# Turns moved into the product banks of a powered-attention stage, and the first steps of the ternary FFN laid out anew

## The diff under test

Keys turned and rows turned back leave the ring: before the ternary steps they use `ps_num` and `ps_den` in turn, claimed once the product before has been read, and the next product waits for the keys to be read. `TURN` places two channel blocks in the first product of a round. The rows turned back follow the values of the next round. Layernorm rows x3 (rounds 0 to 2) and x4 (rounds 0 to 2) go to ScalarE, with a shift made on VectorE; x4 rows of rounds 0 and 1 stood on GpSimd. The four weight loads get four buffers. Division and split of the last product stand before quotients 2 and 3, a query block before the last quarter of the projection. The ternary steps' numbers are laid out anew.

```diff
-        w_raw = [res[:, 0], res[:, 1]]
+        w_raw = [res[:, 0], res[:, 1], zT[:].rearrange("p c b q -> p c (b q)"), vT[:].rearrange("p c b q -> p c (b q)")]
+        shift3, shift4 = sb("d_shift3", [P, TB]), sb("d_shift4", [P, TB])
...
-        TURN = ((0,), (1, 2), (3,), ())
+        TURN = ((0, 1), (2,), (3,), ())
...
+        side = [use for r in range(TG - 1) for use in [("kx", r, c) for c in range(KT)] + [("zn", r, i) for i in range(TB) if r + 2 < TG]]
...
         def bank(*use):
+            if use in side_place:
+                return (ps_num, ps_den)[use[2] % 2]
...
         def claim(pe, *use):
+            if use in side_place:
+                kind, r, i = use
+                products = (r + 2) * KT if kind == "zn" else (r + 1) * KT + [i in cs for cs in TURN].index(True)
+                pe.wait_ge(S["o_read" if i % 2 == 0 else "excess_ready"], products)
+                if kind == "zn" and i >= 2:
+                    pe.wait_ge(S["zn_read"], r * TB + i - 1)
+                elif kind == "kx" and r and i < 2:
+                    pe.wait_ge(S["zn_read"], r * TB)
+                return
...
             for c in (K, O):
-                sp.wait_ge(S["w_split"], (c - 1) * KT)
-                sp.dma_start(w_raw[c % 2], w_dram[c]).then_inc(w_loaded[c % 2], 16)
+                sp.dma_start(w_raw[c], w_dram[c]).then_inc(w_loaded[c], 16)
...
+            def x3_row(t, i):
+                act.wait_ge(S["shift3_ready"], t + 1)
+                act.activation(res[:, t % 2, i], res[:, t % 2, i], ACT.Identity, bias=shift3[:, i:i + 1], scale=ln3.rstd[:, i:i + 1]).then_inc(S["x3_ready"], 1)
+
+            def x4_row(r, i):
+                act.wait_ge(S["shift4_ready"], r + 1)
+                act.activation(res[:, r % 2, i], res[:, r % 2, i], ACT.Identity, bias=shift4[:, i:i + 1], scale=ln4.rstd[:, i:i + 1]).then_inc(S["x4_ready"], 1)
...
+            def shifts(ln, shift, ready, n):
+
+                dve.wait_ge(ln.rstd_ready, n + 1)
+                dve.scalar_tensor_tensor(shift[:], ln.moments[:, :, 0], -1.0, ln.rstd[:], ALU.mult, ALU.mult).then_inc(ready, 1)
...
-            for c in (Q, K):
-                fold(c)
-                w_lows(c)
-            w_lows(O)
+            for c in (Q, K):
+                fold(c)
+            for c in (Q, K, O):
+                w_lows(c)
...
                 if more:
                     xT_lows(t + 1, range(KT))
-                if recur:
-                    quotient(r, 2)
-                divide(t, 3)
-                if recur:
-                    quotient(r, 3)
-                oT_lows(t, 3)
+                divide(t, 3)
+                oT_lows(t, 3)
+                if more and recur:
+                    quotient(r, 2)
+                    quotient(r, 3)
                 if more:
                     residual(t)
                     x3_statistics(t)
                     ln3.variances(dve, t)
-                    x3_rows(t)
+                if more and recur:
+                    z_row(r, 0)
+                if more:
+                    shifts(ln3, shift3, S["shift3_ready"], t)
+                if more and recur:
+                    for i in range(1, TB):
+                        z_row(r, i)
+                    x4_statistics(r)
+                    x4_variances(r)
...
+                if t:
+                    pe.wait_ge(S["bonus_ready"], (t - 1) * KT + sum(len(cs) for cs in TURN[:m + 1]))
                 nc.tensor.matmul(ps_den[:], blocks[:], sq_q[:, m % 2], start=True, stop=False)
...
                 out_proj(t, 2)
-                if not more:
+                if more:
+                    columns("q", t + 1, 0)
+                else:
                     hidden(0)
                 out_proj(t, 3)
                 if more:
-                    columns("q", t + 1, 0)
                     columns("k", t + 1, 0)
                     for i in range(TB):
                         values(t + 1, i)
+                        if recur:
+                            row_back(t - 1, i)
```

More of the change, by code:

```diff
@@ L1281, in powered_wkv_ternary @@
             keys_ready entry_ready bonus_ready ev_ready p_ready q_scan part_ready num_ready den_ready den_ln den_inv_ready
-            z_part z_ready zn_read x4_ready tail_full""".split()
+            z_part z_ready zn_read x4_ready tail_full side_full shift3_ready shift4_ready""".split()
         S = {n: sem("d_" + n) for n in names}
-        w_loaded = [sem("d_w_loaded0"), sem("d_w_loaded1")]
+        w_loaded = [sem(f"d_w_loaded{c}") for c in range(4)]
         F = {n: sem("f_" + n) for n in """w_signs in_var_ready in_rstd_ready quant cols_ready xq_ready evacuated g_done u_done y_done g_ready silu_ready
@@ L1296, in powered_wkv_ternary @@
             for m in range(KT):
[L1297 to L1303, removed]
+                uses += [("su", t, m)] + ([("q", t, m + 1), ("k", t, m + 1)] if m < 3 else [])
             if t + 1 < TG:
@@ L1307, in powered_wkv_ternary @@
         place = {use: n for n, use in enumerate(uses)}
+        side = [use for r in range(TG - 1) for use in [("kx", r, c) for c in range(KT)] + [("zn", r, i) for i in range(TB) if r + 2 < TG]]
+        side_place = {use: n for n, use in enumerate(side)}
         emptied = {"xt": (S["xT_split"], 4), "v": (S["v_ready"], 4), "q": (S["q_ready"], 4), "k": (S["k_ready"], 4), "su": (S["sums_read"], 4),
                    "kx": (S["bonus_ready"], 4), "zn": (S["zn_read"], 4), "ft": (F["evacuated"], TURNS)}
-        slots = {1: [("zn", 2, 0)], 2: [("zn", 2, 1)], 3: [("zn", 2, 2)], 5: [("zn", 2, 3)],
[2 rows of a table removed]
+        slots = {3: [("zn", 2, 0)], 4: [("zn", 2, 1)], 5: [("zn", 2, 2)], 6: [("zn", 2, 3)],
[2 rows of a table added]
                  27: [("ft", 2, 0)], 28: [("ft", 2, 1)], 29: [("ft", 2, 2)], 30: [("ft", 2, 3)], 31: [("ft", 2, 4), ("zn", 3, 0)],
@@ L1347, in filled @@
         def filled(instruction, *use):
-            instruction.then_inc(S["tail_full"] if use in tail_place else ring_full[place[use] % 2], 1)
+            instruction.then_inc(S["side_full"] if use in side_place else S["tail_full"] if use in tail_place else ring_full[place[use] % 2], 1)
         def await_full(eng, *use):
-            if use in tail_place:
+            if use in side_place:
+                eng.wait_ge(S["side_full"], side_place[use] + 1)
+            elif use in tail_place:
                 eng.wait_ge(S["tail_full"], tail_place[use] + 1)
@@ L1484, in in_power @@
                 gps.tensor_tensor(in_rstd[:, r], in_var[:], ln4.power[:], ALU.pow).then_inc(F["in_rstd_ready"], 1)
[L1486 to L1489, removed]
             for t in range(TG):
@@ L1496, in _ @@
                             entry_values(t - 1, c)
[L1497 to L1501, removed]
                 if t < TG - 1:
                     ln3.power_step(gps, t)
+                    if t:
+                        ln4.power_step(gps, t - 1)
+                        in_power(t - 1)
                     lower_keys(t)
@@ L1510, in _ @@
             for n in range(TG * NB):
-                if n == 3:
+                if n == 4:
                     ln3.power_step(gps, TG - 1)
[L1513 to L1522, removed]
+                if n in (8, 10, 18, 19):
+                    entry_values(3, (8, 10, 18, 19).index(n))
+                if n in (30, 44, 53):
+                    ln_out.power_step(gps, (30, 44, 53).index(n))
                 if n == 38:
@@ L1530, in _ @@
                     lower_keys(TG - 1, (2, 3))
-                if n == 12:
+                if n == 8:
                     ln4.power_step(gps, 2)
@@ L1551, in w_highs @@
                 else:
-                    act.wait_ge(w_loaded[c % 2], 16 * (c // 2 + 1))
+                    act.wait_ge(w_loaded[c], 16)
                 for kt in range(KT):
-                    act.activation(w_h[:, c, kt], w_raw[c % 2][:, kt], ACT.Copy).then_inc(S["w_high"], 1)
+                    act.activation(w_h[:, c, kt], w_raw[c][:, kt], ACT.Copy).then_inc(S["w_high"], 1)
             def values(t, i):
@@ L1610, in _ @@
                 values(0, i)
-                if i in (1, 3):
+                if i in (0, 2):
                     w_highs((Q, K)[i // 2])
@@ L1673, in _ @@
                         columns("k", t, m + 1)
+                    if t >= 2 and m < 2:
+                        x4_row(t - 2, 2 * m)
+                        x4_row(t - 2, 2 * m + 1)
+                    if not more and m == 3:
+                        for k in range(TURNS):
+                            evacuate(0, k)
                     if recur and m:
@@ L1676, in _ @@
                     if not more and m == 3:
-                        for k in range(TURNS):
-                            evacuate(0, k)
                         signs(0)
+                    if more and m == 3:
+                        xT_highs(t + 1, (0, 1))
                     inverse(t, m)
                 if more:
-                    xT_highs(t + 1, range(KT))
+                    xT_highs(t + 1, (2, 3))
```

(99 more changed lines are left out.)

## The computation

```python
# powered attention, 16 heads of 32
q = feature_map(x @ Wq.T); k = feature_map(x @ Wk.T); v = x @ Wv.T     # feature_map: layernorm(x*gamma + beta)
attn = where(tril, (q * D**-0.5 @ k.T) ** 2, 0)
o = (attn @ v) / (attn.sum(-1) + EPS) @ Wo.T
x3 = layernorm(x2 + o)
# WKV recurrence over 128 positions, k = x3, v = context
y = (A * p + E * vt) / (A * q + E);  p, q = decayed running sums
x4 = layernorm(x3 + y)
# ternary FFN, 512 -> 2048 -> 512
xq = activation_quant(rms_norm(x4))
p = silu(xq @ sign(Wg).T) * (xq @ sign(Wu).T)
out = layernorm(x4 + p @ sign(Wd).T)
```

## Where the time went without the edit

| quantity | value |
|---|---|
| time, median of 3 runs | 2281.43 us (2280.99 to 2282.12) |
| profiled execution, its own time | 2283.01 us |
| span of the profile | 2281.3 us |
| TensorE busy, whole span | 2075.7 us (91%) |
| VectorE busy | 1087.1 us (48%) |
| ScalarE busy | 832.5 us (36%) |
| GpSimd busy | 456.1 us (20%) |
| TensorE busy from 1840 to 1880 us, a stretch of 40 us inside the rounds | 30.12 us, granted clock 0.95 |
| TensorE busy from 1960 to 2000 us, about the end of the rounds | 29.05 us, granted clock 0.83 |
| TensorE busy from 2120 to 2160 us, later ternary steps | 40.00 us, granted clock 1.00 |

### Profiler output for the unedited kernel

One profiled execution on the slowest core, in us unless ns is written; L12 is line 12 of the kernel. 1 busy time (PEld: TensorE's weight loads), 2 busy tenths in 40 slices (PEclk: granted clock), 3 DMA queues, 4 the chain that ended last, 5 costly groups with the idle time before them and its releaser, 6 DMA issues. The chain is left out here.

```text
span 2281.3 us, 29477 instructions
## 1 busy us (share of the span) xinstructions
PE 2075.7 (91%) x11200; PEld 1655.3 (73%) x11200; DVE 1087.1 (48%) x1825; ACT 832.5 (36%) x1682; POOL 456.1 (20%) x367
## 2 busy tenths in 40 slices
PE   8999999999999996899994999999588888789996
PEld 6888888888888885787783887888467666556664
DVE  2333333333333334667764531331456776888763
ACT  4333333433343333222212422222254352567542
POOL 3000200200030001111100222222123252434432
PEclk9999999999999997999997999999799999889998
DMA  4002002000200001111004220110310120251001
GB/s 185 18 31 98 18 18 92 19 18 18 92 18 18 18 18 74 56 37 37 19 1 149 93 102 29 74 50 25 114 77 1 38 75 19 112 173 49 19 19 37
DMA packets 25920, 123.12 MB, mean 54 GB/s; under 512 B 3632, under 2 KB 3696, under 8 KB 14576
## 3 DMA queue, kind: packets, MB, share of 16 engines
q1 hardware_dynamic: 23408, 113.59, 13.5%
q10 hardware_dynamic: 2432, 8.46, 1.1%
HBM read 107.29 MB, written 14.75 MB: 53 GB/s over the span
## 5 line engine op out<-in xcount | busy, mean ns | idle before, releaser
L60 PE MATMUL a_ring<-a_xT_h,a_w_h 128*128 128x512 f32 x512 | 208.6, 407 | 5.2 <-POOL a_w_l L157 2.9
L249 DVE COPY a_kT<-a_ring 128x512 f32<-128x512 f32 x64 | 44.3, 692 | 331.4 <-PE a_ring L62 315.4
L62 PE MATMUL a_ring<-a_xT_h,a_w_l 128*128 128x512 f32 x512 | 200.3, 391 | 0.0
L61 PE MATMUL a_ring<-a_xT_l,a_w_h 128*128 128x512 f32 x512 | 199.9, 390 | 0.0
L157 POOL TENSOR_TENSOR a_w_l<-a_w_raw,a_w_h 128x512 fp32r<-128x512 f32 x64 | 80.9, 1301 | 594.2 <-ACT a_w_h L163 594.1
L1090 DVE TENSOR_TENSOR c_act_m<-c_act_f,c_mask_rows 128x512 f32<-128x512 f32 x64 | 44.3, 692 | 225.9 <-ACT c_act_f L979 219.4
L922 POOL TENSOR_TENSOR c_act_l<-c_act_m,c_act_h 128x512 fp32r<-128x512 f32 x64 | 82.6, 1290 | 294.1 <-ACT c_act_h L981 294.1
L192 ACT ACTIVATE a_probs<-a_ps_s,a_negmax 128x128 f32<-128x128 f32 x256 | 90.5, 366 | 94.5 <-DVE a_negmax L256 94.5
L1508 POOL TENSOR_TENSOR d_oT_l<-d_inv_o,d_oT_h 128x512 fp32r<-128x512 f32 x64 | 87.0, 1359 | 162.0 <-ACT d_oT_h L1649 161.9
L207 ACT ACTIVATE a_v<-a_ring 128x512 f32<-128x512 f32 x64 | 38.0, 597 | 219.2 <-PE a_ring L62 216.8
L60 PEld LDWEIGHTS a_ring<-a_xT_h,a_w_h 128*128 128x128 f32 x512 | 96.4, 188 | 24.1 <-POOL a_w_l L157 7.3
(11 more groups left out here) (359 smaller groups left out, 5261.1 us busy)
## 6 DMA issues: line engine op xcount, KB each, us to landing
a_xT_raw<-in_xT_dram SPq DMA_DIRECT2D x16, 1024.0 KB, 4.8
a_w_raw<-in_w_attn_dram SPq DMA_DIRECT2D x12, 1024.0 KB, 10.2
f_raw<-in_w_ternary_dram SPq DMA_DIRECT2D x12, 1024.0 KB, 4.9
c_res<-in_w_ffn_dram SPq DMA_DIRECT2D x32, 256.0 KB, 3.2
c_mask_rows<-c_mask_dram ACTq DMA_DIRECT2D x16, 512.0 KB, 3.7
a_w_raw<-in_w_attn_dram SPq DMA_DIRECT2D x16, 256.0 KB, 6.3
acc<-in_x_dram SPq DMA_DIRECT2D x1, 4096.0 KB, 20.9
b_c_raw<-in_ctxT_dram SPq DMA_DIRECT2D x4, 1024.0 KB, 6.4
```

Source lines behind the costliest of these rows:

```text
L60: nc.tensor.matmul(out, st_h, mv_h, start=first, stop=False)
L61: nc.tensor.matmul(out, st_h, mv_l, start=False, stop=False)
L62: return nc.tensor.matmul(out, st_l, mv_h, start=False, stop=last)
L249: dve.tensor_copy(kT[:, j % 2], ring[2 * (j % 2) + 1][:]).then_inc(k_ready, 1)
```

## A guess before measuring

TensorE was taken to bound the powered rounds and first ternary steps, so the change pays by waits removed from its order. Terms of 33 us less 4 us of new waits leave 29, so 2252 us, range 2234 to 2272.

## Timing with the edit

Run time went down by 1.7%.

The changed kernel takes 2243.12 us (median of 4 runs, 2240.99 to 2245.84) against 2281.7 us before (2280.99 to 2282.12): a ratio of 0.9832, 95% interval 0.9815 to 0.9849, or 38.6 us less. The profiled execution took 2243.58 us, its span is 2241.7 us, 39.6 us shorter than before.

The account below looks back on a forecast made before the run.

Parts of the forecast that it names:

- net 29: Whole change: 33 us of waits taken out of TensorE's order, less 4 us of new waits.
- the last division: Output projection's last quarter: dividing and splitting ahead of six quotients, plus a query block, returns 14 of 19.4 us.
- the new waits: Products waiting for ScalarE to read keys, and lowered keys after a longer VectorE tail: 4 us lost in all.
- busy nine tenths of the time: Powered rounds and first ternary steps: TensorE bounds the kernel, losing time in waits for VectorE and ScalarE.
- The clock: TensorE's clock: nothing counted for it in the forecast.
- The weight load that shares a buffer: Weight loads: sharing a buffer costs one wait of 5.9 us, which separate buffers remove.
- The key norms' 6 us: Transposed keys: late norms, then a ring bank, cost 8.7 us; turns in the product banks return 6.
- GpSimd's layernorm rows: Scaled values: the 4.5 us wait follows from rows of 3.12 us on GpSimd; moving them to ScalarE returns 4.
- The ternary steps' 3 us: Ternary steps: the 4.0 us wait for z rows goes with the layernorm rows' move, 3 us back.
- The way to a slower end: Rounds 1 to 3: nine products wait some 6 us each for shared banks, 54 us, about 2302 us; chance slower 0.09.

## Review

### Why the prediction was right, and which of its terms were off

The kernel became 38.6 us faster; the forecast was 29 us, at 2252 us, with a range that holds the measured 2243.1. The direction and the mechanism were right: TensorE's waits set the time of these rounds, and the time followed the waits that were taken out of its order. Several sizes were off, and some steps named the wrong cause. That the sum of waits came out near (26.7 us less idle time against a net 29) is partly luck: the last division gave more than forecast, and the new waits took more. One reading was wrong too: TensorE was said to be busy nine tenths of the time in the rounds and the first ternary steps; in the stage it was busy 558.4 of 674.9 us, 83%, and between 64% and 90% in its five stretches (three up to the first block of the output projection in rounds 0, 1 and 2, one up to its last quarter in round 3, and the rest). So more than a tenth of the time was idle.

**The main cause** is the order of the last division in each round. TensorE's last quarter of the output projection used to wait for the split of the divided product, 19.4 us in four places; VectorE did recurrence quotients ahead of the split. With division and split first, and a block of query columns in front of the quarter, that wait is 0.3 us. With the old order put back alone, in rounds 0 to 2, the changed kernel took 2263.4 us, 20.3 more; with the new order made alone in the kernel before, 2259.5 us, 22.9 less. VectorE's part of it is the larger: put back alone it cost 11.8 us, TensorE's block 4.4.

**The wait for the last division was sized at 14 us** and 19.1 us of it went. The forecast expected part of the wait to stay; the trace shows nearly all of it gone.

**The clock was taken at nothing, and this is what left the forecast short.** TensorE's idle time in the stage fell by 26.7 us, close to the net 29 of the forecast, but its busy time fell by another 10 to 11 us with the same instructions. Some 8 us of that are the clock: 60.6 us of busy time at the lower level became 44.6. Behind the old 7.04 us wait at the end of round 2 matmuls took 0.63 us instead of 0.40 for 3 us, at 1.2 GHz instead of 2.4; with the wait that slow stretch went too. Putting the old order of the last division back cost more than its wait for the same reason: 20.3 us in time, of which 15.3 were that wait, with 10.2 us more of busy time at the lower level, worth 5.1.

**The new waits were sized at 4 us** and came to 13.6 for the lowered keys alone. The forecast put a delay of these keys down to VectorE's longer list at the end of a round; what held them was GpSimd's own list. GpSimd computes a power of the second layernorm ahead of them and stands there 14.48 us for a variance that VectorE has only after z rows. With the lowering moved ahead of that power the kernel took 2233.5 us, 9.6 less than the changed kernel: so much of the change's gain was given away by one position in GpSimd's list.

**The weight load that shares a buffer was given the whole 5.9 us wait**, and this step had the cause wrong. In the kernel before, that load had landed at 1642.3 us, and VectorE came to its weight only at 1649.9, straight from the split of the weight ahead of it, in front of which it had stood 2.34 us for ScalarE:

```profile
1647.51 2.50 DVE L1743 TENSOR_TENSOR d_w_l<-d_res,d_w_h 128x512 fp32r<-128x512 f32 x4 [2.34 <-ACT d_w_h L1554]
1649.92 2.29 DVE L1732 TENSOR_TENSOR d_res<-d_res,d_gamma 128x2048 f32<-128x2048 f32 x1
```

The changed kernel folds both weights ahead of either split, and VectorE does not stand there. The wait for split weights fell from 9.7 to 7.1 us, by 2.6 and not by 5.9: the second of the two waits is 3.2 us.

**The key norms' 6 us came, but mostly not by the means named.** All TensorE waits for norms fell from 13.1 us to 4.7 (3.3 and 1.4). The 13.1 are the 8.7 of the turned keys and two more of the kernel before:

```profile
PE d_ring L2217 <- DVE d_norms L1780: 3.2, 1, 3.2
PE d_ring L60 <- DVE d_norms L1780: 1.2, 1, 1.2
```

The forecast put its 6 us to the turns' new banks. With the turns back in the two ring banks the kernel took 2246.9 us, 3.8 more, and the turned keys waited only 3.1 us for norms. What took out the rest stays open: the new order of VectorE's list, in which fractions stand behind the norms, was not undone by itself; and the 13.6 us of new waits for lowered keys, which stand ahead of turns in that kernel too, may give the norms time.

**GpSimd's layernorm rows** took 3.12 us each and the values behind them made TensorE wait 4.5 us; on ScalarE a row takes 0.81 us and this wait is gone, against 4 forecast.

**The ternary steps' 3 us** did not come as idle time: the 4.0 us wait for z rows is gone, but a wait of 4.0 us appeared in the first steps, since six quotient operations, which stood ahead of the last split of round 3, now stand ahead of the next product. VectorE's timeline in the changed kernel:

```profile
1972.03 0.68 DVE L1963 TENSOR_TENSOR d_inv_o<-d_weights,d_ring 128x512 f32<-128x512 f32 x1
1972.63 0.69 DVE L1954 TENSOR_TENSOR d_weights<-d_ps_num,d_norm_cols 128x512 f32<-128x512 f32 x1
1973.23 0.68 DVE L1855 TENSOR_TENSOR d_den<-d_den,d_den_inv 128x512 f32<-128x512 f32 x1
...
1977.56 0.69 DVE L1858 SCALAR_TENSOR_TENSOR d_zT<-d_den,d_zT 128x512 f32<-128x512 f32 x1
1978.17 0.68 DVE L1963 TENSOR_TENSOR d_inv_o<-d_weights,d_ring 128x512 f32<-128x512 f32 x1
```

Between the gate of one step (L1954) and the next product (L1963) stand 4.9 us of quotients (1973.23 to 1978.17), and TensorE waits in them. The stretch from the last quarter to the end is still 4.5 us shorter, but its idle time is not (26.7 us before, 27.1 after); TensorE was busy at the lower clock for 11.6 us of it before and for 3.4 after, which makes 4.1 us.

**The way to a slower end**, products that wait 6 us each for ScalarE to read keys out of their bank, did not come: no such wait stands in TensorE's list of waits.

What no run isolates: of the 38.6 us, 20 to 23 are the last division's order and about 4 the product banks', which is within the spread of the runs; the other 12 to 15 are spread over the stage (the kernel before with the new order of the last division alone is longer than the changed one by 1.8, 2.8, 2.1, 3.0 and 4.6 us in those five stretches), and their split between rows on ScalarE, VectorE's order, weight buffers and the layout of the ternary steps is read from waits only.

### What to carry to other kernels

In engines that run their lists in order, look at the longest repeated wait of the bounding engine, find what stands ahead of its releaser in the releaser's own list without being needed for it, and move that behind; then check the lists of the other engines for the same fault, as this change, which gained 38.6 us, lost 9.6 at one new place. Price a wait of TensorE together with the slow stretch behind it: here 26.7 us less idle time went with 10 to 11 us less busy time, some 8 of them by the clock.

### What was not expected of the hardware

The same layernorm row, 128x512 in 32-bit floats, took 2.09 to 4.37 us on GpSimd in the kernel before and 0.81 us on ScalarE in the changed one. The clock behind a wait did not follow from the length of that wait alone. In the kernel before, matmuls took 0.63 us behind the wait of 7.04 us at the end of round 2 and 0.39 behind that of 2.00 us at the end of round 0. Of two waits of the same kind, the longer one can be the one without a slow stretch. First the kernel before, then the changed kernel with the turns back in the ring:

```profile
1863.81 0.66 PE L2198 MATMUL d_ring<-d_ident,d_xs 128*128 128x128 f32 x4 [2.22 <-DVE d_norms L1780]
...
1864.53 0.39 PE L61 MATMUL d_ring<-d_xT_l,d_w_h 128*128 128x512 f32 x1
```

```profile
1940.73 0.66 PE L2216 MATMUL d_ring<-d_ident,d_xs 128*128 128x128 f32 x4 [2.00 <-DVE d_norms L1803]
...
1941.62 0.63 PE L61 MATMUL d_ring<-d_xT_l,d_w_h 128*128 128x512 f32 x1
```

Nor does the first matmul tell: in the changed kernel with the quotients alone put back ahead of the last split, the first one behind a wait of 4.43 us took 0.51 us, the next ones 0.60 and 0.63, until 3.7 us behind the wait. What a wait costs in clock is therefore read behind each wait in the trace, over several matmuls, and not from its length.
